# Three Toeplitz slots, four row slots and filters stored in halves in a dynamic convolution kernel

## What was changed

Rows get a ring of 4 slots, and the buffer XS grows from 4096 to 5000 elements. Toeplitz matrices get 3 slots for packs 0 to 26; from pack 27 two slots alternate. The third slot lies in the buffer N, in the area that the first high halves of the second tile take from pack 28 on; the filters' staging area moves to the front of N. GpSimd zeroes one more slot. The shifted filters of tiles 1 to 3 are stored in two halves of 64 partitions each, at packs 1, 3, 8, 10, 14 and 17, where they were stored whole at 1, 6 and 12; whoever waits for a tile's store waits for both halves. ScalarE's wait for all stores moves from its first high half of tile 1 to its first of tile 0.

```diff
@@ -73,10 +73,10 @@
 K_SCALE = 256.0
 W_SCALE = 32.0
 F_SCALE = 8.0
-X_RING, R_RING, T_RING, Y_RING, B_RING = 3, 3, 2, 2, 4
+X_RING, R_RING, T_RING, Y_RING, B_RING = 4, 3, 3, 2, 4
 OUTS = CT * CHUNKS
 O_RING, O_LEAD = 8, 5
-XS_SIZE = 4096
+XS_SIZE = 5000
 LAST_OUT = 2
 RAW_SLOTS = 6
 NR = 4
@@ -92,7 +92,9 @@
 HIGHS_AT = {2 * PPT + 3 + m: (m,) for m in range(CHUNKS)} | {
     3 * PPT + 4 + m: (CHUNKS + 2 * m, CHUNKS + 2 * m + 1) for m in range(CHUNKS // 2)}
 
-FR_STORE_AT = (1, 6, 12)
+T_SHRINKS = 3 * PPT + 3
+FR_PARTS = 2
+FR_STORE_AT = {1: (1, 0), 3: (1, 1), 8: (2, 0), 10: (2, 1), 14: (3, 0), 17: (3, 1)}
 SPREAD_TAPS_AT = {4: 2, 10: 3}
 SHARED, LOWS_MEANWHILE, LOWS_EARLY = CHUNKS + 2, 2, 3
 assert LOWS_EARLY + 3 * LOWS_MEANWHILE >= CHUNKS and SHARED + 2 * LOWS_MEANWHILE <= (CT - 2) * CHUNKS
@@ -177,9 +179,8 @@
         WR = N[:, CT * PHASED + 2 * CT * QKV:CT * PHASED + 2 * CT * QKV + 2 * C].bitcast(F32)
         assert CT * PHASED + 2 * CT * QKV + 2 * C <= CT * NROW
 
-        S_AT, S_RING = PHASED, 2
-        T1_AT = S_AT + S_RING * SREC
-        assert T1_AT + PACK * TOEP <= (CT - 1) * PHASED
+        S_AT, S_RING, T1_AT, T2_AT = 0, 2, 2 * PHASED, PHASED
+        assert S_AT + S_RING * SREC <= PHASED and PACK * TOEP <= PHASED and CT > 3
 
         W1f = N[:, (CT - 1) * PHASED:(CT - 1) * PHASED + 2 * CT * QKV].bitcast(F32).rearrange("p (t k) -> p t k", t=CT)
 
@@ -409,9 +410,18 @@
                 return TW, ARENA, PACK * TOEP + at
             return RAW, (R_RING - 1) * PAIR * PACK * RROW, n % R_RING * PAIR * PACK * RROW + at
 
+        def t_slot(k):
+
+            return k % T_RING if k < T_SHRINKS else (k - T_SHRINKS) % 2
+
+        def t_user(k):
+
+            earlier = [j for j in range(k) if t_slot(j) == t_slot(k)]
+            return earlier[-1] if earlier else None
+
         def toeplitz(k):
 
-            return (N, CT * NROW, T1_AT) if k % T_RING else (TW, ARENA, 0)
+            return ((TW, ARENA, 0), (N, CT * NROW, T1_AT), (N, CT * NROW, T2_AT))[t_slot(k)]
 
         def filters_in_slot(k, packs, g, h):
 
@@ -435,6 +445,10 @@
 
             return bass.AP(YD, (t * P + p0 * PC) * HW + g * SH * PIX,
                            [[P * PIX, (p1 - p0) * PACK], [GC * SH * PIX, SV], [1, SH * PIX]])
+
+        def fr_landed(i, t):
+
+            return (i + 1) * (FR_PARTS if t else 1) * 16
 
         def uses(ring, k, of=PACKS):
 
@@ -552,7 +566,8 @@
                         sp.dma_start(filters_in_slot(0, 1, g, h), filters_stored(0, 1, g)).then_inc(raw_first, 16)
                 for k in range(PACKS):
                     if k in FR_STORE_AT:
-                        store_filters(FR_STORE_AT.index(k) + 1, 0, P, fr_stored[FR_STORE_AT.index(k) + 1])
+                        t, part = FR_STORE_AT[k]
+                        store_filters(t, part * P // FR_PARTS, (part + 1) * P // FR_PARTS, fr_stored[t])
                     ahead = k + PAIR
                     if k == 0:
                         fetch_filters(0)
@@ -561,7 +576,7 @@
                     if k % PAIR == 0 and ahead < PACKS:
                         if ahead % PPT == 0:
 
-                            sp.wait_ge(fr_stored[ahead // PPT], (i + 1) * 16)
+                            sp.wait_ge(fr_stored[ahead // PPT], fr_landed(i, ahead // PPT))
                             apart(sp)
                         fetch_filters(ahead // PAIR)
                     if k >= X_RING:
@@ -754,7 +769,8 @@
                 pool.wait_ge(mx_in, i * 3 + 3)
                 pool.memset(TW[:, 0:PACK * TOEP].bitcast(F32), 0.0).then_inc(t_zeroed, 1)
                 pool.memset(TW[:, PACK * TOEP:ARENA].bitcast(F32), 0.0).then_inc(raw_zeroed, 1)
-                pool.memset(N[:, T1_AT:T1_AT + PACK * TOEP].bitcast(F32), 0.0).then_inc(t_zeroed, 1)
+                for at in (T1_AT, T2_AT):
+                    pool.memset(N[:, at:at + PACK * TOEP].bitcast(F32), 0.0).then_inc(t_zeroed, 1)
 
                 for t in range(2):
                     add(i, t, range(SH - POOL_ADDS, SH))
@@ -949,10 +965,9 @@
                     if tile_at(k, VAR_AT - 1) is not None:
                         root(tile_at(k, VAR_AT - 1), 1)
                     for m in HIGHS_AT.get(k, ()):
-                        if m == CHUNKS:
-
+                        if m == 0:
                             for u in range(CT):
-                                act.wait_ge(fr_stored[u], (i + 1) * 16)
+                                act.wait_ge(fr_stored[u], fr_landed(i, u))
                                 apart(act)
                         high(i, m)
                 root(CT - 2, 1)
@@ -1256,7 +1271,7 @@
                 def spread_taps(t):
 
                     if t >= S_RING:
-                        v.wait_ge(fr_stored[t - S_RING], (i + 1) * 16)
+                        v.wait_ge(fr_stored[t - S_RING], fr_landed(i, t - S_RING))
                     for c in range(SH):
                         at = S_AT + t % S_RING * SREC + c * COPY
                         v.tensor_copy(
@@ -1281,9 +1296,9 @@
                         per_image, used = uses(R_RING, n, PAIRS)
                         v.wait_ge(raw_in[n % R_RING], (i * per_image + used + 1) * 2 * GC * 16)
                     if k < T_RING:
-                        v.wait_ge(t_zeroed, i * 2 + k + 1)
+                        v.wait_ge(t_zeroed, i * T_RING + k + 1)
                     else:
-                        v.wait_ge(pack_done, i * PACKS + k - T_RING + 1)
+                        v.wait_ge(pack_done, i * PACKS + t_user(k) + 1)
                     home, rp, r_at = raw_slot(k)
                     into, tp, t_at = toeplitz(k)
                     for g in range(GC):
```

## The program it belongs to

```python
x = x + L0(gn(x))        # x is (16, 512, 64, 64) f32, gn: group norm, 32 groups
x = x + L1(gn(x))

def L0(x):               # filters made from the image, one 7x7 filter per channel
    key = softmax(K_w @ x + K_b, over the 4096 pixels)         # 49 keys
    filters = (x @ key.T).reshape(b, 512, 7, 7)
    filters = relu(norm(c0_w @ filters + c0_b) * ln_w + ln_b)  # norm over 512 x 7 x 7
    filters = c1_w @ filters + c1_b
    return depthwise_conv7x7(x, filters, padding=3)

def L1(x):               # double attention, 128 wide
    A  = WA @ x + bA
    Bm = softmax(WB @ x + bB, over the 128)
    Vm = softmax(WV @ x + bV, over the 128)
    return WR @ ((A @ Bm.T) @ Vm) + bR
```

## Where the time went without the edit

| | |
|---|---|
| time, median of 3 runs | 915.09 us (908.37 to 918.79) |
| the profiled execution's own time, and its span | 911.23 us, 909.1 us |
| spans of the 8 cores in it | 891.8 to 909.1 us |
| TensorE busy | 627.7 us (69%) |
| VectorE busy | 625.1 us (69%) |
| ScalarE, GpSimd busy | 387.2 us (43%), 332.4 us (37%) |
| convolution matmuls (L1600) busy, both images | 159.7 + 138.9 us |
| chain that ended last | TensorE 37%, VectorE 24%, DMA 17%, ScalarE 9%, issue 5% |

### One profiled run, no edit

One profiled execution on the slowest core, in us unless ns is written; L12 is line 12 of the kernel. 1 busy time (PEld: TensorE's weight loads), 2 busy tenths in 40 slices (PEclk: granted clock), 3 DMA queues, 4 the chain that ended last, 5 costly groups with the idle time before them and its releaser, 6 DMA issues.

```text
span 909.1 us, 19767 instructions; the slowest of 8 cores (891.8 to 909.1 us)
## 1 busy us (share of the span) xinstructions
PE 627.7 (69%) x8044; PEld 522.2 (57%) x8044; DVE 625.1 (69%) x1047; ACT 387.2 (43%) x825; POOL 332.4 (37%) x253
## 2 busy tenths in 40 slices
PE   0233765778868962399987576598785875179988
PEld 0233765778868961266643376598685874146643
DVE  4767664545869797769868755454879797774457
ACT  1874530211232445376588743122222355186530
POOL 2657550003025548432266405000307355552210
PEclk9956886988988986689989988699998997579999
DMA  8735316989793932886049993699895854000017
GB/s 277 267 142 188 125 41 170 232 196 195 178 249 95 239 89 64 337 264 234 1 124 314 329 312 122 181 239 263 208 232 146 196 128 115 0 1 1 1 73 297
DMA packets 133626, 155.96 MB, mean 172 GB/s; under 512 B 42912, under 2 KB 108960, under 8 KB 127904
## 3 DMA queue, kind: packets, MB, share of 16 engines
q1 hardware_dynamic: 90176, 121.42, 44.4%
q10 hardware_dynamic: 43360, 33.28, 15.2%
HBM read 83.37 MB, written 71.30 MB: 170 GB/s over the span
## 4 chain that ended last, share of the span: by engine, by line
PE 37%; DVE 24%; DMA 17%; ACT 9%; issue 5%; POOL 3%; ACTq 3%; SPq 2%; DVEq 0%; POOLq 0%
PE bank L1600 13%; PE bank L1626 12%; DVE TW L1290 5%; DMA YN<-convolved 4%; PE bank L1672 4%; DMA XS<-normalized 3%; DVE N L1290 3%; DVE X L1301 3%; DMA convolved<-YS 3%; PE bank L1525 3%; ACT N L845 3%; DVE ST L1131 3%; DVE N L1091 2%; DMA out<-RAW 2%; PE bank L1544 2%
## 5 line engine op out<-in xcount | busy, mean ns | idle before, releaser
L1600 PE MATMUL bank<-XS,TW 128*128 128x120 f16 (+1 forms) x2304 | 159.7, 240 | 77.1 <-DVE TW L1290 48.5
L1600 PEld LDWEIGHTS bank<-XS,TW 128*128 128x128 f16 x2304 | 154.9, 109 | 80.6 <-issue 50.3
L933 ACT ACTIVATE YS<-bank,SCM 128x128 f32<-128x128 f32 x256 | 72.9, 367 | 246.8 <-PE bank L1600 203.4
L1600 PE MATMUL bank<-XS,N 128*128 128x120 f16 (+1 forms) x2304 | 138.9, 223 | 12.1 <-DVE N L1290 8.0
L1626 PE MATMUL bank<-N 128*128 128x384 f16 x768 | 144.2, 342 | 3.5 <-DVE N L1100 2.9
L1600 PEld LDWEIGHTS bank<-XS,N 128*128 128x128 f16 x2304 | 134.8, 100 | 13.3 <-issue 11.4
L694 POOL TENSOR_TENSOR X<-X,YN 128x1024 f32<-128x1024 f32 x10 | 38.9, 3906 | 232.1 <-DMA YN<-convolved 232.1
L1626 PEld LDWEIGHTS bank<-N 128*128 128x128 f16 x768 | 78.3, 102 | 53.2 <-issue 9.9
L1290 DVE COPY TW<-RAW 32x1536 f16<-32x1536 f16 x88 | 60.8, 691 | 56.5 <-PE bank L1600 41.5
L822 ACT ACTIVATE N<-X,NRM 128x512 f16<-128x512 f32 x64 | 80.8, 1305 | 34.2 <-DMA convolved<-YS 13.6
L1131 DVE BATCH_NORM_STATS2 ST<-X 128x6 f32<-128x512 f32 x128 | 80.2, 679 | 13.6 <-POOL X L694 8.0
(11 more groups left out here) (144 smaller groups left out, 1081.0 us busy)
## 6 DMA issues: line engine op xcount, KB each, us to landing
XS<-normalized SPq DMA_DIRECT2D x64, 288.0 KB, 5.4
X<-x SPq DMA_DIRECT2D x16, 1024.0 KB, 17.7
convolved<-YS ACTq DMA_DIRECT2D x64, 256.0 KB, 5.4
YN<-convolved ACTq DMA_DIRECT2D x56, 256.0 KB
RAW<-filters SPq DMA_DIRECT2D x160, 60.0 KB, 4.7
normalized<-N SPq DMA_DIRECT2D x4, 2304.0 KB, 8.4
normalized<-N SPq DMA_DIRECT2D x8, 1152.0 KB, 17.6
layer<-X SPq DMA_DIRECT2D x4, 2048.0 KB, 15.8
```

Of the source, the lines that this page charges most:

```text
L933: act.activation(YS[:, s, at], bank[k % B_RING][:, at], ACT.Copy, scale=SCM[:, n:n + 1]).then_inc(ys_ready, 1)
L1600: mm = pe.matmul(o, lhs, rhs, start=(n == 0 and wl == 0 and xl == 0), stop=(n == len(blocks) - 1 and wl == 1))
```

## Expected

TensorE's convolution waits for builds and rows (86.6 us) were taken to bound the kernel; 13 us from builds plus 10 us from rows, less 4 us for the clock, gave 19 us net: 896 us, range 878 to 912 us.

## On the chip

The edit cost 1.2% of the run time.

The changed kernel takes 924.31 us (median of 4 runs, 920.42 to 927.95), the kernel before 912.04 us (4 runs, 908.37 to 918.79). The ratio is 1.0124, with a 95% interval of 1.0078 to 1.0171: the change makes the kernel slower by about 1.2%, where a gain of 2% was forecast. The medians are of all runs of a kernel; the ratios and their intervals leave out runs in which one die ran slower than the other, so a ratio can differ a little from that of two medians. The profiled execution took 923.65 us, the span of its slowest core, core 4, is 921.6 us, and the eight spans run from 907.7 to 921.6 us (891.8 to 909.1 us before).

What follows compares the result with a forecast made beforehand.

Steps and rivals of the forecast that it cites:

- TensorE waits for whichever of builds, rows and its own matmuls comes last: In the convolution, over both images: 48.5 + 8.0 us of waits for builds and 30.1 us for rows, 86.6 in all.
- The longest build wait: 9.1 us, taken for an image's first build, which no slot shortens: 2 x 9.1 of 56.5 us stay.
- The third Toeplitz slot hides one pack of each VectorE detour: VectorE builds one pack earlier, hiding 4.2 us per detour such as the residual add; a third of 38.3 us, 13 us.
- The fourth row slot and the halved stores: Row fetches move a pack forward behind smaller store blocks; a third of 30.1 us of row waits, 10 us, comes back.
- A faster TensorE asks for the same bytes sooner: DMA engines are 88% busy from 180 to 230 us, so not all the open time returns; a third was counted.
- 4 us go back to a lower granted clock under denser matmuls: On TensorE in the convolution, 4 us of the gain are given back to a lower clock.
- The 5.83 us given for a pack at the lower clock: A pack's 72 TensorE matmuls take 4.20 us at the higher clock, and up to 5.83 us otherwise.
- The added zeroing lies beside builds and costs nothing: The added zeroing on GpSimd lies beside builds that already run, and costs nothing.
- The other side: Saturated DMA engines delay row and filter loads by 4.74 us at four places per image; about 925 us, chance 0.05.

## Afterwards

### Why the prediction was wrong

The main cause of the measured outcome is the fourth slot for phase rows, and in it one thing: row fetches wait for the pack four before instead of three before. With that wait alone put back the kernel took 915.1 us where the changed one took 924.3 us and the one before 912.3; with three row slots it took 915.6 us. A gain of 19 us had been forecast, down to 896 us. The other two parts do not carry the loss: halved stores alone in the kernel before took 912.9 us, whole stores in the changed kernel 925.8 us, two Toeplitz slots in it 921.5 us.

- **TensorE waits for whichever of builds, rows and its own matmuls comes last.** Right as a reading, but it stopped a step short. The build of pack 14 came late because VectorE does it after the residual add, and the add waits for convolved rows that go to DRAM and back. From pack 9's eviction to the end of build 14 took 25.8 us before and 26.6 us after. No row slot and no Toeplitz slot stands in that chain. The longest build wait was rightly taken for the first build of an image, which no slot shortens: 9.1 us before, 9.3 us after.
- **The third Toeplitz slot hides one pack of each VectorE detour; 38.3 us are open, 13 us were counted.** This step failed. In the changed kernel TensorE had finished pack 13 and stood 10.25 us, and the build it stood for was behind the add in VectorE's order. With two slots in place of three the kernel took 921.5 us, no more than with three. With three slots and the add moved behind one more build it took 919.0 us, about 5 us less, and TensorE then waited 7.44 us at the next build. What was gained there came from VectorE's order; the slot alone brought nothing.
- **The fourth row slot and the halved stores open 30.1 us of waits for rows; 10 us were counted.** This is the step with the wrong sign. Waits for rows fell by 13.1 us, to 17.0, which is more than forecast, but waits for builds rose by 28.7 us, to 85.2. With the old row wait put back, waits for rows were 31.8 us and waits for builds 61.4 us, and the kernel was 9.2 us faster. So a row wait had been put down as time that could be had, and it was not: TensorE met the time again at the next build. The same wait had held back the sync queue (129.5 us of standing at row fetches before, 29.1 us after), and letting that queue go cost time. The halved stores, counted in the same term, gave nothing: alone in the kernel before they took 912.9 us against 913.5.
- **A faster TensorE asks for the same bytes sooner, so only a third of the open time comes back.** Named, and mis-sized: nothing came back, and 12.3 us were lost. The bytes did move sooner, with a DMA share of 1.01 where it was 0.88 and 247 GB/s where it was 204 from 180 to 230 us, but what released them was the shorter row wait, ahead of any gain of TensorE.
- **4 us go back to a lower granted clock under denser matmuls.** The clock did fall, but behind idle time and not behind denser matmuls. Pack 14 took 7.04 us after 10.25 us of idle, and the packs that ran without a wait took 4.20. Over the cores and both images pack 14's matmuls took 6.1 us after 10.6 us of idle, where they took 4.2 us after 2.7 (medians). With the old row wait put back they still took 6.1 us, after 4.1 us of idle, so this is no part of what that wait gave back. The 5.83 us given for a pack at the lower clock was one row; on the same core of the kernel before packs took up to 6.89 us. The mean granted clock over the cores and runs was 0.857 after and 0.864 before.
- **The added zeroing lies beside builds and costs nothing.** Wrong: it lies ahead of the builds, on the chain that leads to the first filter store. VectorE spreads the first filters while GpSimd still zeroes. The kernel before, core 0, VectorE:

```profile
137.63 1.13 DVE L1262 COPY N<-FR 128x672 f16<-128x672 f16 x4
```

and GpSimd, done at 136.29 us:

```profile
133.52 2.77 POOL L757 MEMSET N<- 128x3072 f32 x1
```

The changed kernel, core 0, VectorE:

```profile
137.10 2.24 DVE L1277 COPY N<-FR 128x672 f16<-128x672 f16 x4
```

and GpSimd, done at 138.38 us:

```profile
133.00 5.38 POOL L773 MEMSET N<- 128x3072 f32 x2
```

The spread takes 2.24 us in place of 1.13, and the first store goes out that much later, in both images, which is 2.2 us. From the first of these copies to the image's first eviction took 17.7 us before, 19.2 us after, and 17.7 us with two Toeplitz slots and so without the added zeroing (medians of the cores and images). Of the four copies the first took 1.49 us and ended at 138.59 us, right behind the memset that ended at 138.38; the others took 0.32 to 0.35 us. The Trainium skill, "SBUF — State Buffer", section "SBUF: two separate sides", has it that VectorE, in some of its modes, and GpSimd contend for one port pair, which the one that starts first holds for its whole instruction. By that rule a copy that needs the pair waits for a memset that is under way, and the trace agrees: the four copies together are 1.11 us longer.

- **The other side: the DMA engines saturate, and stores issued earlier delay rows and filters, for 925 us.** It had a chance of 0.05. The time came within 1 us by luck. The engines were busier (a share of 1.01), but the stores were not the way: storing whole removed most of the stall at pack 4 and none of the loss (925.8 us).

What stays open is by which way the earlier row fetches cost their 9.2 us. With the old row waits back, the stretch from pack 9 to build 14 is 2.9 us shorter, and the four fetches of convolved rows in it issue in 2.5 us in place of 4.7. That it is the two queues issuing together which draws it out fits the traces. Yet holding row fetches only around the time at which convolved rows are fetched back shortened the stretch just as much and left the time at 922.9 us; the core in the middle of the eight gained 5.1 us and the slowest did not. Holding them only elsewhere gave 930.8 us. Moving the attention weights out of the way gave 926.0 us. A second candidate is ScalarE's wait, ahead of an eviction, for an earlier store of convolved rows: 40.6 us before, 64.5 us after, 42.1 us with the row waits back (medians of the cores). It is not the whole either, for with the row fetches held only elsewhere it was 49.8 us and the kernel took 930.8. No run changed it alone. With the row waits put back, 2.8 us of the loss remain (915.1 against 912.3 us; 3.5 us by the ratio of 1.0038). The zeroing's delay, 1.1 to 1.5 us in each image, fits into that; it was not tested by itself, only together with the third Toeplitz slot (921.5 against 924.3 us, with intervals that overlap).

### What to carry to other kernels

A wait in an in-order queue also paces what stands behind it: before giving a ring one more slot, ask what that queue will issue once it no longer waits, and beside which other transfers that will run. Before adding a buffer in front of a consumer that waits, follow the wait back through the producer's program order; if another instruction with its own wait stands ahead, reorder first. Waits that an engine shows for two causes are not a sum to be won: when one goes, the other grows until the longest chain is reached.

### What the runs showed of the hardware

Issuing from one queue took longer while the other issued too: four fetches took 4.80 us beside eight of the sync queue and 2.43 us when that queue stood still, and eight filter fetches took 8.20 us against 5.93. Over the eight cores and both images the medians for these four fetches are 4.7 us in the changed kernel and 2.5 us with the old row waits. From 200 to 215 us the DMA share was 1.07 on the first of these cores and 0.96 on the second, so whether the other queue or the busier engines hold the issue is not shown. The Trainium skill, "DMA: Bandwidth & Descriptors", section "Issuing engines are not separate DMA queues", says that transfers started by different engines run on the same 16 DMA engines and interleave. By that rule the transfers of the two queues get into each other's way, and the trace agrees as far as it goes: the four fetches took 4.80 us to issue in place of 2.43, and the eight beside them 8.20 in place of 5.93.

Seventy-two matmuls took 4.20 us when TensorE had not waited, and 5.82 to 7.04 us behind 4.26 to 10.25 us of idle time. The mean granted clock was 0.864 in the kernel before and 0.857 in the changed one. A VectorE copy that met a GpSimd memset took 1.49 us in place of 0.32 to 0.35 us and ended 0.21 us behind it.
